# A recommendation tower on one core: the last tile of 128 samples becomes two tiles of 64

### Which function is being tuned?

```python
e = jnp.stack([tbl_0[ids[:, 0]], tbl_1[ids[:, 1]], ..., tbl_26[ids[:, 26]]], axis=1)   # 512 x 27 x 128
interactions = jnp.einsum('bfd,bgd->bfg', features, features)
x = interactions.reshape(B, F * F)[:, TRIL_IDX]                                        # 512 x 351
z = jnp.concatenate([bottom_mlp_out, x], axis=1)
h = jnp.concatenate([z, r_bottom_mlp_out], axis=1)                                     # 512 x 607
h = jnp.maximum(h @ W_top1 + b_top1, 0.0)                                              # 512 x 512
h = jnp.maximum(h @ W_top2 + b_top2, 0.0)                                              # 512 x 256
y = h @ W_top3                                                                         # 512 x 1
```

### What does the change do?

The list of tiles gets 64, 64 in place of its last 128, and with it one more row in `TURNS`. Tile 3 and tile 4 have two batches each. A gather, a transpose, a pack or a layer matmul of these tiles has 64 samples in place of 128; the number of gathers goes from 76 to 95. The ids of the first three tiles and of the last two come by two DMAs, and the first gather waits for both.

```diff
-TILES = [128, 128, 128, 128]
+TILES = [128, 128, 128, 64, 64]
...
-TURNS = [[0, 1, 1, 1, 0, 1, 1], [1, 0, 1, 0, 1, 0, 2], [0, 1, 0, 1, 0, 1, 2], [0] * 7]
+TURNS = [[0, 1, 1, 1, 0, 1, 1], [1, 0, 1, 0, 1, 0, 2], [0, 1, 0, 1, 0, 1, 2], [1, 1, 0, 0, 1, 0, 2], [0] * 7]
...
-            sp.dma_start(ids_sb[:, :, :], ids.rearrange("(t p) f -> p t f", p=128)).then_inc(ids_loaded, 16)
+            whole = TILES.count(MAXT)
+            sp.dma_start(ids_sb[:, 0:whole, :], ids[0:MAXT * whole, :].rearrange("(t p) f -> p t f", p=MAXT)).then_inc(ids_loaded, 16)
+            sp.dma_start(ids_sb[0:TILES[LAST], whole:, :],
+                         ids[MAXT * whole:, :].rearrange("(t p) f -> p t f", p=TILES[LAST])).then_inc(ids_loaded, 16)
...
-            pool.wait_ge(ids_loaded, 16)
+            pool.wait_ge(ids_loaded, 32)
```

### What does the profiler show before the change?

How to read it: one execution, slowest core, us unless ns; L and a number is a source line. 1 busy time by engine, 2 the same in 40 slices (tenths; PEclk the granted TensorE clock), 3 DMA queues, 4 the chain that set the end, 5 groups by cost and what they waited for, 6 DMA issues and landing times.

```text
span 170.0 us, 2102 instructions
## 1 busy us (share of the span) xinstructions
PE 117.8 (69%) x752; PEld 104.9 (62%) x752; DVE 78.7 (46%) x196; ACT 74.4 (44%) x183; POOL 78.1 (46%) x82
## 2 busy tenths in 40 slices
PE   6599999986500850111039549959999987989895
PEld 6578888864300841000039449948999987889893
DVE  6879999863300000000083442357704992268421
ACT  3377899870401200000085431169612995259501
POOL 4778877777777777775067474730000000000000
PEclk9959999999985598555555987995799999999999
DMA  3999999511221212212011111210000000000000
GB/s 69 330 393 386 364 334 366 162 46 48 56 54 46 62 46 53 55 46 62 0 33 50 46 46 31 50 46 0 0 0 4 0 0 0 4 2 2 4 0 0
DMA packets 7453, 14.02 MB, mean 82 GB/s; under 512 B 2769, under 2 KB 3793, under 8 KB 7442
## 3 DMA queue, kind: packets, MB, share of 16 engines
q1 hardware_dynamic: 4866, 8.89, 15.1%
q0 software_dynamic: 2432, 4.99, 10.5%
q10 hardware_dynamic: 144, 0.00, 0.0%
HBM read 13.87 MB, written 0.00 MB: 82 GB/s over the span
## 4 chain that ended last, share of the span: by engine, by line
PE 44%; another core or an unknown queue 28%; ACT 21%; DMA 3%; issue 2%; SPq 1%; DVE 0%; ACTq 0%
ACT pairs L356 16%; PE feat_ps L452 15%; PE prod_ps L466 10%; PE h_ps L514 6%; PE feat_ps L482 5%; ACT turned L356 4%; DMA raw<-hot_tables_dram 3%; PE feat_ps L434 3%; PE h_ps L530 2%; PE h_ps L497 1%; ACT upper L356 1%; PE h_ps L540 1%; PE prod_ps L514 1%; PE h_ps L434 1%
## 5 line engine op out<-in xcount | busy, mean ns | idle before, releaser
L238 POOL DMA_INDIRECT gathered_sb<-tbl_dram,ids_sb x76 | 77.4, 1018 | 33.6 <-issue 21.9
L466 PE MATMUL prod_ps<-turned 128*122 128x104 f32 x256 | 37.5, 308 | 28.9 <-ACT pairs L356 11.6
L261 DVE COPY pairs<-prod_ps 26x48 f32<-26x48 f32 (+1 forms) x128 | 30.9, 242 | 53.0 <-remote 41.8
L466 PEld LDWEIGHTS prod_ps<-turned 128*122 128x122 f32 x256 | 35.3, 223 | 31.1 <-issue 18.2
L356 ACT ACTIVATE pairs<-prod_ps 26x48 f32<-26x48 f32 (+1 forms) x128 | 32.6, 255 | 42.2 <-remote 29.9
L452 PE MATMUL feat_ps<-onehot,upper 128*128 128x512 f32 x64 | 25.9, 426 | 4.2 <-DVE onehot L304 2.2
L356 ACT ACTIVATE turned<-feat_ps 128x512 f32<-128x512 f32 (+1 forms) x15 | 15.6, 1043 | 26.0 <-remote 14.6
L452 PE MATMUL feat_ps<-onehot,lower 128*128 128x512 f32 x64 | 24.3, 397 | 0.0
L304 DVE TENSOR_SCALAR onehot<-shifted 128x1024 fp32r<-128x1024 f32 x28 | 19.1, 731 | 5.2 <-PE feat_ps L452 3.8
L452 PEld LDWEIGHTS feat_ps<-onehot,upper 128*128 128x128 f32 x64 | 12.6, 199 | 8.0 <-DVE onehot L304 3.0
L434 PE MATMUL feat_ps<-ident,gathered_sb 128*128 128x128 f32 x57 | 10.9, 317 | 9.1 <-issue 9.1
(11 more groups left out here) (40 smaller groups left out, 63.9 us busy)
## 6 DMA issues: line engine op xcount, KB each, us to landing
raw<-hot_tables_dram SPq DMA_DIRECT2D x8, 512.0 KB
hot_ids_sb<-hot_ids_dram SPq DMA_DIRECT2D x8, 256.0 KB, 4.3
gathered_sb<-tbl_dram,ids_sb POOLq DMA_INDIRECT x76
w1p_sb<-w1p_dram SPq DMA_DIRECT2D x1, 768.0 KB
w1b_sb<-w1b_dram SPq DMA_DIRECT2D x1, 512.0 KB
w_sb<-w_dram SPq DMA_DIRECT2D x1, 512.0 KB
packing_sb<-packing_dram SPq DMA_DIRECT2D x1, 448.0 KB
bottom_sb<-bottom_dram SPq DMA_DIRECT2D x1, 256.0 KB
```

The source lines that it names most:

```text
L238: nc.gpsimd.indirect_dma_start(out=gathered_sb[0:n, t % 2, f, :], out_offset=None, in_=cold_tables[f], in_offset=bass.IndirectOffsetOnAxis ...
L261: last = copy(dst.rearrange("p c b -> p b c"), src)
L466: last = nc.tensor.matmul(prod_ps[0:ROWS, m % 2, i, 0:QUADS * G], turned[:, b:b + QUADS, :].rearrange("p b f -> p (b f)")[:, 1:1 + ROWS], ...
```

### How long did it take before?

| | |
|---|---|
| time, median of 3 runs | 172.27 us (171.26 to 177.29) |
| the profiled execution's own time | 171.82 us |
| its span | 170.0 us |
| mean granted TensorE clock, share of full speed | 0.849 |
| PE busy | 117.8 us (69%), 752 matmuls |
| VectorE busy | 78.7 us (46%) |
| ScalarE busy | 74.4 us (44%) |
| GpSimd busy | 78.1 us (46%), of it 76 gathers: 77.4 us |
| share of the ended-last chain on PE | 44% |
| share of it on ScalarE | 21% |

### What was expected?

The kernel's end was taken as set in turn by ScalarE's copies in a tile's batches, then pack and layers on TensorE alone. Terms 9.3 + 0.9 + 0.2 - 3.6 = 6.8 us gave 179.0 us, 175.3 to 182.0 in 8 cases of 10.

### What happened to the run time?

Change in run time: +15.1%.

The changed kernel takes 198.23 us (median of 10 runs, 196.71 to 204.04) against 173.32 us for the kernel before in the same series. The ratio is 1.1514, 95% interval 1.1438 to 1.1589: slower by 15%. Some executions of each kernel take several per cent longer than the others of the same kernel, and every ratio here, and every time of an experiment, is of the faster ones.

What follows compares the result with a forecast made beforehand.

Steps and rivals of the forecast that it cites:

- Gathers counted as off the path: GpSimd's gathers: claimed to be off the path, since GpSimd has nothing to do from 112 us on; no cost in the sum.
- the second load of ids: Start of the kernel: the ids' second load may cost 0.2 us.
- One more tile change: End of kernel: adds 7.4 us of pack, layer 1 and turns, plus 1.94 us of first products with copying engines idle, 9.3 us.
- a turn ahead of batch 0: Tile 3: one turn ahead of its first batch, four transposes at 0.22 us each, adding 0.9 us.
- a turned copy among ScalarE's: ScalarE's batch copies: one added turned copy, about half of 1.07 us, set off against a halved one in tile 2.
- Narrow matmuls: Small tiles on TensorE: weight load sets the pace, so only about 0.04 us back on each of some 80 matmuls, 3 us.
- smaller copies: Copies in the tails: smaller ones give back 0.6 us.
- The rival in which matmuls halve with their columns: Matmuls fall from 0.22 to 0.11 us, about 8.5 us back, time about 173.7 us; chance of within 2%: 0.13.

### Why was the prediction wrong?

Forecast was 179.0 us (175.3 to 182.0), slower; measured was 198.2 us. The direction was right, the size was not. The main cause of the loss was not in the sum: 19 more gathers, issued while tiles 1 and 2 are worked on, make TensorE's completion signals late, and those two tiles alone lost 13.4 us.

- **Gathers counted as off the path: this step failed.** The prediction said that they cost nothing, as GpSimd is idle from 112 us on and nobody waits for rows. It looked only at when rows are needed. In this kernel TensorE's signals, for copies and for the next gathers alike, come late once a burst of gathers has run for some us, and until it is over. In the changed kernel two batches of products that TensorE's records end by 112.5 us were signalled at 120.5 us, 2.5 us after the end of the last gather of a burst that the new tile 4 had lengthened by four; before the change the same two batches were copied 1.9 and 3.2 us after their recorded ends. Tiles 1 and 2, which the diff leaves alone, lost 7.9 and 5.6 us, 13.4 us of 27.7. The four-tile kernel with only 19 unread gathers added takes 182.4 us, 1.0544 times the time before (1.0429 to 1.0658), and loses 11.0 us in the same two tiles. The changed kernel with one set of 128-row gathers for both small tiles takes 184.3 and 186.6 us and has them back at 22.2 and 18.4 us (22.6 and 18.6 before). So it goes with the number of gathers, 95 for 76, and not with the rows, which are the same; the second load of ids, which this kernel also lacks, is no cause (last point). Memsets in place of the unread gathers cost nothing (171.7 us); plain transfers of as many rows cost 1.1% (1.0063 to 1.0163).
- **The sign was in the profile of before.** Its largest piece of chain is 26.70 us from 58.62 us, a wait with no known releaser, ended by an event that let VectorE and ScalarE go together at 85.3 and 85.4 us. The prediction read the end of the kernel only, because the change acts there. Without the gathers of tile 2 that first signal comes at 58.5 us and the kernel takes 151.1 us.
- **One more tile change: right to within 1 us.** 9.3 us of pack, layer 1, turns and first products, and 0.9 us for a turn ahead of batch 0, were forecast. Measured from the pack of tile 2 to the last pack: 27.7 us for 18.0, so 9.7 us, and the same with one set of gathers for both small tiles. In the changed kernel's chain 6.70 us of it are from the pack to the next products (7.4 forecast), 1.75 us those products (1.94), 0.39 us the turn and 0.61 us a turned copy among ScalarE's, which the prediction had set off against a shorter one. The turn was counted twice too long. The reading of the counts in the chain was wrong there: they are matmul records without weight loads, two for a float32 matmul of the program and one for a transpose, so x4 is two matmuls but four transposes, and these took 0.39 us.
- **Narrow matmuls: cause right, gain too large.** The prediction had the weight load set the pace and still gave back 3 us for columns, 0.04 us on each of 80 matmuls with no row behind the 0.04, and 0.6 us for smaller copies. The seven matmuls of a pack went from 1.80 to 1.75 us, under 0.01 us each. With one set of gathers for both small tiles the whole last tail, at full clock, gave back 0.6 us of 10.6. The rival in which matmuls halve with their columns is wrong: a record has 276 ns at 64 columns and at 128, and the pack's pace is the 1.75 us for 1.80.
- **The last tail's clock: not foreseen.** The prediction took the last tail at full clock. The granted clock was full (2.4 GHz) from 154.3 to 185.0 us and 0.5 (1.2 GHz) from there to the end; twelve layer-1 records took 2.56 us where at full clock they took 1.34. That is 4.2 us over the tail of before. It came again when only the second load of ids was moved late (clock 0.5 from 186.8 us to the end at 200.3 us), and not with one set of gathers for both small tiles, where the last tail has the same work. Ahead of the fall TensorE had done the two last batches of products and a layer 2, and waited 1.0 us for copies; in the run that kept its clock too. One difference the traces show: both runs that lost it had a late signal in tile 2 and half clock behind it (147.4 to 154.3 us in the changed kernel), and the run that kept it had full clock from 107.0 us through its last tail. Whether one leads to the other was not tried, so the cause stays open.
- **The second load of ids** was put at 0.2 us. The first gather starts at 3.75 us for 3.11. With the load moved late the kernel took 202.2 and 205.0 us, so nothing of the loss comes back with it; its first pack starts 4 us later, as it does with one set of gathers for both small tiles, for a reason that was not tried.

Why a burst of gathers delays TensorE's signals is not settled. Shown is that a busy GpSimd is not enough, that plain transfers do a fifth of it, and that the time goes up with more gathers and down with fewer. Gathers under way are not the whole condition: in the first 41 us of the changed kernel they run without a pause and signals come on time, and 3 us into one of its later bursts a signal still does (recorded at 139.83 us, seen at 139.85 us). Nor is it settled whether the signals alone are late: in the kernel before TensorE's records from 62 to 79 us are single matmuls, 1.4 to 2.8 us apart, so the engine itself may be held. Transfers without an index from GpSimd's queue were not tried. The Trainium skill ("SBUF — State Buffer", section "Who interferes with whom") says that no DMA contends with a compute engine, and that TensorE shares no port. No trace here shows a conflict on a port, but the runs do show work of TensorE that is seen late under transfers: 19 unread gathers, for which none of the compute engines waits, cost the kernel 5.4%. All times here were taken with the hardware profiler on; whether recording takes part in the delay can't be told from these runs.

### What carries over to other kernels?

Count indirect gathers as a cost by number, even where nobody waits for their rows: here 19 more cost 9 to 10 us, and 19 fewer gave 21 us in one run. A tile can be cut for compute while its gathers stay whole, with the small tiles turned from both halves of the partitions (184.3 us for 198.2). But where weight loads set TensorE's pace, as here, where a pack of half the columns takes 1.75 us for 1.80, a narrower tile only adds a tile change. Two engines that wake in the same instant from a wait without a known releaser, long after the matmuls that they need, are the sign to look for; read the longest such piece of the chain even if the change acts elsewhere.

### What was not expected of the hardware?

TensorE's signals came 26 us after the recorded end of their matmuls under gathers in the kernel before (59.4 us recorded, 85.3 us seen) and 44 us in the changed kernel (the second batch of tile 0: 47.0 and 90.8 us). Without the gathers of tile 2 the first of these is seen after 0.04 us. A gather of 64 rows kept GpSimd for 0.90 us and one of 128 rows for 0.94 us, and both left 0.30 us to the next: half the rows are 3% cheaper (1.21 us from start to start for 1.25).
